# Second stage of an audio tower: Fourier transform ahead of the query product

### What is the reference?

```python
Z = _layernorm(Z, g2, b2)            # fold: end of the first stage
h = Z @ Wf + bf                      # 64 x 247 x 128
x = _layernorm(h)
q = x @ W + b                        # second stage
q_fft = rfft(q, axis=1)              # 247 tokens -> 124 frequencies
corr = irfft(q_fft * conj(q_fft)).mean(axis=-1)
delays = top_k(corr, 7)              # per batch
h = h + mean_of_shifted(q, delays) + x
```

### What was edited?

The matrix `wf` is multiplied once by the scale `g2` (a column per input value), and its product with `b2` is added to the bias row `bfrow`, so that the eviction of the first transpose is a plain copy. The second transpose is dropped: the normalised tokens are the stationary operand of the Fourier product, which gives the transposed spectrum of 128 values x 248 columns. That is copied out by ScalarE, multiplied by `wa`, and the query bias enters through a product with one row (`dcrow`, 247 at frequency zero). VectorE no longer adds the query bias. On VectorE the normalisation of batch t-3 moves ahead of the statistics' condensation of batch t-2, and the evictions of the combined weights (`linear`) move from step 1 to step 0 of the first stage. The matrix `wf` is loaded earlier, by ScalarE's queue.

```diff
 # TensorE, modulation()
+                pe.wait_ge(p_wf, 2)
+                mm(bank[6][0:P, 2 * D:3 * D], b2wide, wf[:, :], start=True, stop=True)
 # TensorE, phase_b
                 b = t - 4
-                    pe.wait_ge(b_xT, b + 1)
-                    wait(pe, b_q, b)
-                    for c in range(C):
-                        last = mm(bank[5][0:P, c * D:(c + 1) * D], B_xT[s][:, c * P:(c + 1) * P], wa[:, :],
-                                  start=True, stop=True)
-                    last.then_inc(b_Q, 1)
+                    pe.wait_ge(b_x, b + 1)
+                    wait(pe, b_fT, b)
+                    for c in range(C):
+                        last = mm(bank[4][:, 0:2 * NF], B_x[s][:, c, :], fwd[:, :, c, :], start=(c == 0), stop=(c == C - 1))
+                    last.then_inc(b_F, 1)
                 b = t - 5
-                    pe.wait_ge(b_q, b + 1)
+                    pe.wait_ge(b_fT, b + 1)
                     wait(pe, b_pw, b)
-                    for k in range(2):
-                        for c in range(C):
-                            last = mm(bank[6][0:NF, k * D:(k + 1) * D], fwd[:, k, c, :], B_q[s][:, c, :],
-                                      start=(c == 0), stop=(c == C - 1))
-                    last.then_inc(b_F, 1)
+                    mm(bank[5][0:NF, 0:D], B_fT[s][:, 0:NF], wa[:, :], start=True, stop=False)
+                    mm(bank[5][0:NF, 0:D], dcrow[:, :], barow[:, :], start=False, stop=True)
+                    mm(bank[5][0:NF, D:2 * D], B_fT[s][:, NF:2 * NF], wa[:, :], start=True, stop=True).then_inc(b_Q, 1)
-                b = t - 3
-                    for c in range(C):
-                        last = tr(bank[4][:, c * P:(c + 1) * P], B_x[s][:, c, :], ident[0:P, 0:P])
-                    last.then_inc(b_T2, 1)
 # ScalarE, phase_b
-                    fn(B_ynT[s], bank[0][:, 0:TP], ACT.Identity, bias=cols[:, 3:4], scale=cols[:, 2:3])\
-                        .then_inc(b_ynT, 1)
+                    copy(B_ynT[s], bank[0][:, 0:TP]).then_inc(b_ynT, 1)
-                    copy(B_xT[s], bank[4][:, 0:TP]).then_inc(b_xT, 1)
+                    copy(B_fT[s], bank[4][:, 0:2 * NF]).then_inc(b_fT, 1)
 # VectorE
+            def feed():
+                dve.wait_ge(w_wf, 32)
+                v.tensor_copy(b2wide, cols[:, 3:4].broadcast_to([D, P])).then_inc(p_wf, 1)
+                v.memset(dcrow[:, :], 0.0).then_inc(p_wf, 1)
 # VectorE, modulation()
+                v.tensor_scalar(wf[:, :], wf[:, :], cols[:, 2:3], None, ALU.mult).then_inc(p_wf, 1)
+                v.tensor_tensor(bfrow[:, :], bfrow[:, :], bank[6][0:P, 2 * D:3 * D], ALU.add).then_inc(p_wf, 1)
+                dve.wait_ge(p_wf, 2)
+                v.memset(dcrow[:, 0:1], float(T)).then_inc(p_wf, 1)
 # VectorE, phase_a
+                if isinstance(t, int) and t == 0:
+                    linear()
                 if isinstance(t, int) and t == 1:
-                    linear()
                     means()
+                    feed()
 # VectorE, phase_b
-                    v.tensor_tensor(B_q[s], bank[5][0:P, 0:C * D].rearrange("p (c d) -> p c d", c=C),
-                                    barow[:, :].unsqueeze(1).broadcast_to([P, C, D]), ALU.add).then_inc(b_q, 1)
```

More of the change, by code:

```diff
@@ L112, in audio_tower @@
     Q4 = 4
-    SMALL, ROWS, ROUTE, MAIN = 9, 3, 5, 12
+    SMALL, ROWS, ROUTE, MAIN = 9, 3, 5, 10
     U, LEAD, TAIL = 4, 8, 6
@@ L160, in audio_tower @@
         bfrow = sb("bfrow", [P, D])
-        barow = sb("barow", [P, D])
+        barow = sb("barow", [1, D])
+        dcrow = sb("dcrow", [1, NF])
         crow = sb("crow", [P, D])
@@ L204, in audio_tower @@
         p_col = sem("p_col")
+        p_wf = sem("p_wf")
+        w_wf = sem("w_wf")
         w_main = sem("w_main")
@@ L219, in audio_tower @@
         (b_bn, b_mv, b_ve, b_rstd, b_yn, b_T, b_ynT, b_H, b_h, b_bn2, b_mv2, b_ve2, b_rstd2, b_x, b_res,
-         b_T2, b_xT, b_Q, b_q, b_F, b_pw, b_P) = [
+         b_F, b_fT, b_Q, b_pw, b_P) = [
             sem(s) for s in ("b_bn b_mv b_ve b_rstd b_yn b_T b_ynT b_H b_h b_bn2 b_mv2 b_ve2 b_rstd2 b_x b_res "
-                             "b_T2 b_xT b_Q b_q b_F b_pw b_P").split()]
+                             "b_F b_fT b_Q b_pw b_P").split()]
         b_sc, c_sc, d_sc = sem("b_sc"), sem("c_sc"), sem("d_sc")
@@ L265, in audio_tower @@
         b1row = piece(P, D)
+        piece = carve(narrow, 4000)
+        b2wide = piece(D, P)
         piece = carve(wide)
@@ L299, in audio_tower @@
         B_x = [piece(P, C, D) for _ in range(2)]
-        B_xT = [piece(D, TP) for _ in range(2)]
-        B_q = [piece(P, C, D) for _ in range(2)]
+        B_fT = [piece(D, 2 * NF) for _ in range(2)]
         B_junk = piece(NF, 2 * D)
@@ L397, in late @@
                         sp.dma_start(ebz[c * E:(c + 1) * E, c, :], expert_b).then_inc(w_eb, 16)
-                main = {3: [(wf[:, :], Wf), (wa[:, :], Wa), (wg[:, :], Wg), (gatew[:, :], gate_w)],
+                main = {3: [(wa[:, :], Wa), (wg[:, :], Wg), (gatew[:, :], gate_w)],
                         4: [(fwd[:, 0, :, :], tab_fwd_cos.rearrange("(c p) f -> p c f", c=C)),
@@ L670, in phase_b @@
             def phase_b(t, r):
-                if isinstance(t, int) and t == 0:
-                    pe.wait_ge(w_main, 16 * MAIN)
                 if isinstance(t, int) and t == 1:
@@ L676, in phase_b @@
                     pe.wait_ge(a_Ge, N)
-                if isinstance(t, int) and t == 3:
+                if isinstance(t, int) and t == 4:
                     pe.wait_ge(a_Ve, N)
-                if isinstance(t, int) and t == 4:
+                    pe.wait_ge(w_main, 16 * MAIN)
+                if isinstance(t, int) and t == 5:
                     pe.wait_ge(a_sub, 2 * N)
@@ L966, in _ @@
                 act.dma_start(dst, src).then_inc(w_route, 16)
-            for dst, src in ((bfrow[:, :], rows(bf, P)), (barow[:, :], rows(ba, P))):
-                act.dma_start(dst, src).then_inc(w_main, 16)
+            for dst, src in ((bfrow[:, :], rows(bf, P)), (wf[:, :], Wf)):
+                act.dma_start(dst, src).then_inc(w_wf, 16)
+            act.dma_start(barow[:, :], ba.unsqueeze(0)).then_inc(w_main, 16)
             def normalise(b, src, dst, scale, s_scale, s_x):
@@ L1028, in phase_b @@
                     normalise(b, h[:, b], [B_yn[s][:, c, :] for c in range(C)], B_sc[s], b_sc, b_yn)
-                b = t - 1
-                if is_live(b, N):
-                    s = (r - 1) % 2
                     act.wait_ge(b_T, b + 1)
                     wait(act, b_H, b - 1)
-                    fn(B_ynT[s], bank[0][:, 0:TP], ACT.Identity, bias=cols[:, 3:4], scale=cols[:, 2:3])\
-                        .then_inc(b_ynT, 1)
-                b = t - 3
+                    copy(B_ynT[s], bank[0][:, 0:TP]).then_inc(b_ynT, 1)
+                b = t - 4
                 if is_live(b, N):
-                    s = (r - 3) % 2
-                    act.wait_ge(b_T2, b + 1)
+                    s = (r - 4) % 2
+                    act.wait_ge(b_F, b + 1)
                     wait(act, b_Q, b - 1)
-                    copy(B_xT[s], bank[4][:, 0:TP]).then_inc(b_xT, 1)
+                    copy(B_fT[s], bank[4][:, 0:2 * NF]).then_inc(b_fT, 1)
                 b = t - 5
@@ L1044, in phase_b @@
                     s = (r - 5) % 2
-                    act.wait_ge(b_F, b + 1)
-                    copy(spectra[:, b].rearrange("p r d -> p (r d)"), bank[6][0:NF, 0:2 * D])
+                    act.wait_ge(b_Q, b + 1)
+                    copy(spectra[:, b].rearrange("p r d -> p (r d)"), bank[5][0:NF, 0:2 * D])
                     wait(act, b_P, b - 1)
                     wait(act, b_pw, b)
-                    fn(B_junk, bank[6][0:NF, 0:2 * D], ACT.Square, accum_out=B_pw[s]).then_inc(b_pw, 1)
+                    fn(B_junk, bank[5][0:NF, 0:2 * D], ACT.Square, accum_out=B_pw[s]).then_inc(b_pw, 1)
             meet(N, U, TAIL, phase_a, LEAD, phase_b)
@@ L1308, in phase_b @@
                 if isinstance(t, int) and t == 0:
-                    dve.wait_ge(w_main, 16 * MAIN)
                     dve.wait_ge(a_y, LEAD)
@@ L1319, in phase_b @@
                     measure(chunks(h[:, t]), B_st[r % 2], b_bn)
-                if is_live(t, N):
                     wait(dve, b_ve, t - 1)
@@ L1335, in phase_b @@
                     measure(chunks(B_h[s]), B_st2[s], b_bn2)
-                b = t - 4
+                b = t - 3
                 if is_live(b, N):
-                    s = (r - 4) % 2
-                    dve.wait_ge(b_Q, b + 1)
+                    s = (r - 3) % 2
                     wait(dve, b_F, b - 1)
-                    v.tensor_tensor(B_q[s], bank[5][0:P, 0:C * D].rearrange("p (c d) -> p c d", c=C),
-                                    barow[:, :].unsqueeze(1).broadcast_to([P, C, D]), ALU.add).then_inc(b_q, 1)
+                    wait(dve, b_res, b - 1)
+                    normalise(b, chunks(B_h[s]), chunks(B_x[s]), B_mv2[s], B_rstd2[s], b_rstd2, b_x)
                 b = t - 2
```

### What does the profiler show before the change?

How to read it: one execution, slowest core, us unless ns; L and a number is a source line. 1 busy time by engine, 2 the same in 40 slices (tenths; PEclk the granted TensorE clock), 3 DMA queues, 4 the chain that set the end, 5 groups by cost and what they waited for, 6 DMA issues and landing times.

```text
span 1859.7 us, 43845 instructions
## 1 busy us (share of the span) xinstructions
PE 1674.4 (90%) x10855; PEld 1372.3 (74%) x10855; DVE 1477.7 (79%) x5868; ACT 1026.4 (55%) x2690; POOL 1019.9 (55%) x1875
## 2 busy tenths in 40 slices
PE   5999999998888889999999888884499999999997
PEld 5999999997767755556666477773388888888886
DVE  4999999997888858999999789999766666666662
ACT  1655655565777746666666577772344444444441
POOL 3777677765777735555555476662444444444440
PEclk8999999999999989999999899997799999999999
DMA  3210011010000000000000000000000000000000
GB/s 86 83 31 29 29 31 31 29 29 1 1 0 0 0 1 1 0 0 0 0 0 0 1 1 0 0 0 1 1 10 16 18 16 15 15 16 16 14 17 25
DMA packets 49820, 26.19 MB, mean 14 GB/s; under 512 B 3124, under 2 KB 49256, under 8 KB 49768
## 3 DMA queue, kind: packets, MB, share of 16 engines
q1 hardware_dynamic: 48856, 25.22, 4.7%
q10 hardware_dynamic: 912, 0.35, 0.1%
HBM read 17.48 MB, written 8.09 MB: 14 GB/s over the span
## 4 chain that ended last, share of the span: by engine, by line
PE 72%; DVE 17%; issue 6%; ACT 2%; POOL 1%; DVEq 1%; DMA 0%; ACTq 0%; POOLq 0%
PE bank L771 6%; PE bank L618 6%; PE bank L934 6%; PE bank L650 6%; PE bank L909 6%; PE bank L783 6%; PE bank L755 4%; PE bank L923 4%; PE bank L901 4%; PE bank L636 3%; PE bank L640 3%; DVE E_xl L1635 3%; PE bank L945 3%; PE bank L660 3%; PE bank L745 2%
## 5 line engine op out<-in xcount | busy, mean ns | idle before, releaser
L558 POOL TENSOR_TENSOR narrow<-E_P,gates 124x488 f32<-124x488 f32 x128 | 126.0, 1006 | 176.7 <-PE bank L945 176.7
L1665 DVE TENSOR_SCALAR wide<-bank,cols 128x244 f32<-128x244 f32 x128 | 60.3, 471 | 152.8 <-PE bank L909 152.8
L466 POOL TENSOR_TENSOR narrow<-narrow,mhalf 124x2 f32<-124x2 f32 (+1 forms) x192 | 165.5, 862 | 15.0
L1151 ACT ACTIVATE narrow<-bank,cols 128x244 f32<-128x244 f32 x256 | 104.9, 461 | 116.4 <-PE bank L901 116.4
L1080 ACT ACTIVATE narrow<-bank,narrow 124x128 f32<-124x128 f32 x512 | 139.3, 383 | 39.2 <-PE bank L783 39.2
L464 POOL TENSOR_TENSOR narrow<-narrow,epsilon 124x2 f32<-124x2 f32 (+1 forms) x192 | 65.9, 343 | 149.9 <-DVE narrow L1239 147.4
L650 PEld LDWEIGHTS bank<-wide 128*124 128x124 f32 x1024 | 123.2, 189 | 32.8 <-issue 29.3
L1170 ACT COPY wide<-bank 122x496 f32<-122x496 f32 x128 | 67.2, 575 | 125.0 <-PE bank L945 124.9
L495 POOL TENSOR_TENSOR wide<-wide,narrow 124x512 f32<-124x512 f32 x128 | 130.5, 1041 | 9.4 <-DVE narrow L1289 9.4
L909 PE MATMUL bank<-narrow,w 128*128 128x244 f32 x512 | 129.5, 375 | 2.6 <-DVE wide L1665 2.6
L771 PE MATMUL bank<-wx,narrow 128*124 128x512 f32 x256 | 129.0, 627 | 0.0
(11 more groups left out here) (228 smaller groups left out, 4876.1 us busy)
## 6 DMA issues: line engine op xcount, KB each, us to landing
wide<-in_x_dram SPq DMA_DIRECT2D x64, 64.0 KB
wide<-in_x_dram SPq DMA_DIRECT2D x64, 62.0 KB
out_dram<-h SPq DMA_DIRECT2D x64, 62.0 KB
wide<-in_x_dram SPq DMA_DIRECT2D x64, 61.5 KB
out_dram<-h SPq DMA_DIRECT2D x64, 61.5 KB
w<-in_L_ffn_W_dram SPq DMA_DIRECT2D x1, 1024.0 KB
wide<-in_L_ffn_beta_w_dram SPq DMA_DIRECT2D x1, 512.0 KB
wx<-in_L_ffn_expert_w_dram SPq DMA_DIRECT2D x1, 512.0 KB
```

The lines of the kernel that those rows point to most:

```text
L466: nc.gpsimd.tensor_tensor(rstd, ve, mhalf[0:ve.shape[0], 0:ve.shape[1]], ALU.pow).then_inc(r_sem, 1)
L558: nc.gpsimd.tensor_tensor(E_PG[0][:, c], E_P[s][:, c, :, :], gate.unsqueeze(2).broadcast_to([P, E, K]), ALU.mult).then_inc(e_PG, 1)
L1151: fn(E_hm[k][:, f, :], bank[3 + k][:, f * Q4 * K:(f + 1) * Q4 * K], ACT.Gelu, bias=b1col[:, e0 + k, f:f + 1], scale=1.0).then_inc(e_hm, 1)
```

### What were the times without the change?

| quantity | value |
|---|---|
| time, median of 3 runs | 1861.86 us (1856.9 to 1862.35) |
| profiled execution | 1861.46 us, span 1859.7 us |
| TensorE matmul busy | 1674.4 us (90%) |
| VectorE busy | 1477.7 us (79%) |
| ScalarE busy | 1026.4 us (55%) |
| GpSimd busy | 1019.9 us (55%) |
| granted TensorE clock, mean | 0.974 |

### What was expected?

The prediction took a TensorE-ScalarE ring to set the second stage's batch time, with no engine full. Saving 11 us there and 2 us at the start, 13 us in all, gave 1849 us, between 1837 and 1859.

### Did it help?

About level: a run takes 0.45% less time than it did.

| kernel | time, median of 16 runs | ratio to before, 95% interval |
|---|---|---|
| before | 1861.82 us (1856.9 to 1863.56) | |
| changed | 1853.22 us (1849.09 to 1855.43) | 0.9955 (0.9947 to 0.9964) |

The kernel became faster by 0.45%, some 8.5 us.

A forecast was written before the change was run, and what follows sets the result against it.

The forecast's parts named there:

- 11 us from the second stage's full steps: Second stage: each batch falls from about 3.25 us to 3.07 us, 0.18 us over some 60 batches.
- 2 us from the start: Kernel start: weight evictions no longer wait behind the second batch's normalisation (1.80 us wait, 0.86 us work); added scaling takes some back.
- a ring of TensorE and ScalarE: Second stage: TensorE transposes, ScalarE evicts, TensorE multiplies and runs its other products before the next transpose; this sets the batch time.
- the new ring: Second stage after the change: 0.41 + 0.37 + 0.21 + 0.45 + 0.96 + 0.74 = 3.14 us, taken as 3.07 us.
- the 3.06 us: Second stage before: wait 0.41, eviction 0.56, wait 0.21, matrix and query products 0.89, Fourier products 0.99 us.
- the tenths that other batches lost: Second stage before: other batches lose some tenths of a us more to the second transpose, waiting for VectorE, and its copy.
- three query products as 0.74 us: Second stage's new ring: the query product becomes three products of 128 columns, about 0.74 us.
- The matrix product: Second stage's new ring: TensorE's product of the transposed tokens with the matrix, forecast at 0.45 us.
- the Fourier products: Second stage's new ring: two products streaming 496 columns instead of 512, at most 0.96 us.
- from the copy to the matrix product: Second stage's new ring: time between ScalarE's eviction and TensorE's matrix product, taken as 0.21 us.

### Why was the forecast right, and where its sum was wrong?

The forecast was 1849 us, within 1837 to 1859, as 11 us from the second stage's full steps and 2 us from the start. The kernel took 1853.2 us in place of 1861.8, inside the range and faster as forecast, but the parts of the sum came out otherwise: the term of 11 us came to nothing, and parts forecast small or not at all made up the 8.5 us. To that extent the near number is luck.

**The main cause of the measured time: the full steps did not get shorter.** They took 192.03 us for 59 steps before the change and 192.78 us after. TensorE has less to stream and one transpose less, VectorE and ScalarE have 15 and 13 us less to do in 140 us of the stage. What the step saved went into the query bias, which became a matmul product of one row between products of 128 rows. With that product, and so the bias, left out, a step took 2.65 us in place of 3.25 and the kernel 1812.5 us. With the same product written with 128 rows (zeros but for the first), a step took 2.86 us and the kernel 1827.1 us. So of the 0.60 us that the bias costs per step, about 0.21 is the added product and 0.39 the change of height. Without that change of height the kernel would have won some 25 us more.

**That a ring of TensorE and ScalarE sets the step: right for the changed kernel.** The forecast said that the step is the round from a transpose over its eviction to the matrix product, the other products and the next transpose. Every shortening of TensorE's products came out in the step (0.39 and 0.60 us), and transposes put back into the 0.46 us for which TensorE waits for the copy left the step at 3.25 us. In these steps work of TensorE in the wait cost nothing, and work outside it cost its full length. Of the kernel before no run tried it, and by the forecast's own terms the new ring, 3.07 us, is no shorter than the 3.06 us that it summed for a step of before: the whole gain had to come from the tenths that other batches lost to the second transpose and its copy. TensorE's wait for VectorE there was 0.26 us per step in the trace before, and it did go.

**The step that failed: three query products as 0.74 us.** That is three quarters of the 0.99 us that four Fourier products, of 124 rows, took before. They take 1.04 us: 0.31, 0.41 and 0.32 against 0.22, 0.21 and 0.22 at full height. The forecast ring of 3.14 us, taken as 3.07, is 3.25 us; with 128 rows it is 2.86, and then the forecast would have been too slow. The matrix product took 0.54 us in place of 0.45; two other terms were off in the other direction: 0.84 us for the Fourier products (0.96 was the bound), 0.05 us from the copy to the matrix product (0.21). So the terms add up to 0.11 us more than the 3.14, of which the query products are 0.30.

The Trainium skill, TensorEngine Tiling (Array Packing), Key Properties, states that "Changing tiling mode (not just tile) drains the TensorE". The trace agrees if an operand of one row counts as another mode than one of 128, which no run here shows by itself: the one-row load begins only with its own matmul, at 574.88 us, while the 128-row load begins 0.11 us ahead of its matmul, under the product before.

**The start: right in kind, too small.** The forecast let 2 us remain of bringing the weight evictions ahead of the second batch's normalisation. That one move, made alone in the kernel before, took 1862.5 to 1858.5 us; undone in the changed kernel, it took 1853.2 to 1859.0 us. By these medians it is about half of the measured gain or somewhat more, and the largest single part of it. How it saves that much is not shown. The products behind the evictions start at 15.98 us in place of 19.47, but in the two traces that lead is gone at the first scores. TensorE's lines there, before the change:

```profile
31.16 3.69 PE L602 MATMUL bank<-wide 128*16 128x128 f32 x32
36.88 3.68 PE L618 MATMUL bank<-wide 128*124 128x128 f32 x16 [2.02 <-DVE bmod L1224]
```

After it the 32 products ahead of the scores start at 28.93 us and take 5.57 us, at a granted clock of 0.65 in place of 1.00. The first scores start at 36.93 us, no earlier than before, and take 2.01 us at a granted clock of 1.00 in place of 3.68 us at 0.54. The 1.7 us by which the first stage ends earlier are the length of these scores, so in these traces they come from the clock.

**The edges of the second stage: not in the sum.** Although the full steps are not shorter, the stage takes 227.5 us in place of 230.6. From its first transpose to its fifth it takes 20.5 us (437.4 to 457.9) and not 23.6 (439.0 to 462.6), and from the last transpose to the product behind the stage 11.0 us (650.8 to 661.8) and not 12.2 (654.7 to 666.9). The two traces of the kernel before and of its variant with the move at the start both show 230.6 us, the three with the one-row bias and the new order 227.5 to 228.0 us. The second transpose alone is not what did it: with it put back the stage takes 228.0 us. Which part of the reordering did is open.

**The rest of the difference lies in stages that nobody touched.** In the two traces compared, 4.9 of 9.7 us come after the second stage. Over the seven traces, of the two kernels and five variants, the rest takes 1182.8 to 1184.7 us or 1188.0 to 1188.3 us, and variants of before and of the changed kernel stand in both groups. Some 4 to 6 us by the timed runs for the move at the start and 3 us by the traces for the second stage would make up the 8.5 us. But the move in the kernel before, with 4 us by the medians, shows 1.1 us at the end of the first stage in its trace and 3.5 us in the rest. So the split between the start and the rest stays open, and whether the change makes the shorter rest more frequent was not settled. The runs as a whole moved: the fastest of the changed kernel is 7.8 us below the fastest of before, the slowest 8.1 us below the slowest.

### What carries over to other kernels?

A small term folded into a matmul accumulation can cost far more than its size when its operand has fewer rows than its neighbours': here 0.60 us per step with one row, 0.21 with 128. Pad a one-row bias to full height, or measure what it does to the loads around it. Heights between one row and 124 were not tried. When a step is a ring over two engines, ask of each part whether it lies in the ring or in one of its waits; taking work out of a wait, or off engines that are not in the ring, changed nothing in the full steps here. A one-line move in the start of a kernel can be worth as much as a redesign of a stage, and should be timed alone before the gain is credited to the redesign. A timed gain is not yet an explained one: the times in a trace also move with the clock.

### What did the runs show of the hardware?

A float32 product of 128 columns took 0.21 to 0.22 us of TensorE between products of 128 rows, and one product of one row among them added 0.39 us beyond the 0.21 that it took with 128 rows: 0.09 before it, 0.20 in it and 0.10 behind it. The Trainium skill, TensorE: Matmul & The Clock Gate, Why this matters for your kernels, says that a single product of 32 rows takes as long as one of 128. A one-row product alone was not measured here; among 128-row products it took 0.41 us, and made its neighbour slower.

The clock moves the marks of equal code by some us. Below are windows of the handover from the third to the fourth stage, which the change does not touch (start:end, length, busy of the five engines, granted clock, DMA); first the kernel before, then the changed one:

```profile
1046.00:1050.00 4.00, 4.00 (x10) 1.77 (x11) 3.75 (x22) 0.97 (x3) 3.08 (x6) 0.66 0.01 2
1050.00:1054.00 4.00, 2.04 (x6) 0.80 (x4) 2.20 (x11) 2.93 (x12) 0.68 (x1) 0.91 0.00 0
1054.00:1058.00 4.00, 3.48 (x11) 2.51 (x12) 1.55 (x10) 0.75 (x2) 2.52 (x6) 0.52 0.01 4
1058.00:1062.00 4.00, 4.00 (x8) 1.63 (x7) 1.57 (x11) 0.25 (x1) 0.00 (x0) 0.63 0.00 0
```

```profile
1042.00:1046.00 4.00, 3.73 (x11) 1.42 (x9) 3.89 (x22) 1.59 (x7) 2.45 (x6) 1.00 0.00 0
1046.00:1050.00 4.00, 1.80 (x11) 1.43 (x12) 2.06 (x13) 2.42 (x9) 2.84 (x5) 1.00 0.01 2
1050.00:1054.00 4.00, 4.00 (x7) 1.52 (x6) 2.28 (x15) 0.25 (x1) 0.36 (x2) 0.57 0.00 0
```

In the kernel before, the granted clock falls towards its lower level (1.2 of 2.4 GHz) twice in this handover, in the changed kernel once; the later fall before and the one after follow windows in which TensorE was busy for 2.04 and 1.80 of 4 us. From the third stage's first products to its last it takes 397.8 us (671.5 to 1069.3) against 394.9 us (666.7 to 1061.6). The other five traces fall in line: in the four with the shorter rest this stage takes 394.2 to 395.1 us and the granted clock of its last 20 us is 0.91; in the three with the longer rest it takes 396.8 to 397.8 us and the clock there is 0.79 to 0.83. That accounts for some 2 to 3 us of the difference between the two groups. At the start of the kernel the same shift shows: the 32 products ahead of the first scores took 3.69 us at a granted clock of 1.00 and the first scores 3.68 us at 0.54 in the traces of the kernel before and of the changed one with the evictions back in step 1, and 5.57 us at 0.65 and 2.01 us at 1.00 in the changed kernel.
